# Graph attention by sorted prefix sums, with diagonal matrices from Pool, in place of the attention matrix

**Profiler page.** The page is one execution under the profiler, slowest core; times in us unless marked ns, Lnnn a source line. Parts: engine busy times, 40 slices in busy tenths (PEclk is TensorE's granted clock), DMA queues, the critical chain, the costliest instruction groups (busy, mean ns, idle before and its releaser), DMA issues.

```text
span 2084.6 us, 33464 instructions
## 1 busy us (share of the span) xinstructions
PE 2033.4 (98%) x12400; PEld 1302.1 (62%) x12400; DVE 1672.0 (80%) x2585; ACT 1225.6 (59%) x1437; POOL 84.9 (4%) x298
## 2 busy tenths in 40 slices
PE   3899999999999999999999999999999999999998
PEld 3754666655666656666656666556666556666553
DVE  6879888888788887888887878887878887888862
ACT  2456555665565665565665566665566665556642
POOL 1000000000000000000000000000000000000000
PEclk8999999999999999999999999999999999999999
DMA  4031223221223221222212222312232212222111
GB/s 162 21 112 41 102 92 111 101 89 62 101 91 111 101 75 67 107 94 110 102 61 80 93 108 101 111 45 97 91 111 101 108 44 101 91 111 101 71 42 71
DMA packets 61870, 186.94 MB, mean 90 GB/s; under 512 B 20113, under 2 KB 20113, under 8 KB 57745
## 3 DMA queue, kind: packets, MB, share of 16 engines
q1 hardware_dynamic: 59968, 186.02, 24.2%
q10 hardware_dynamic: 1872, 0.53, 0.2%
HBM read 119.02 MB, written 67.50 MB: 89 GB/s over the span
## 4 chain that ended last, share of the span: by engine, by line
PE 90%; DVE 6%; DMA 1%; ACT 1%; issue 1%; POOL 0%; ACTq 0%; DVEq 0%; POOLq 0%
PE psO L710 59%; PE psY L696 31%; DVE unused L550 2%; DVE att_f L570 1%; DVE att_sb L575 1%; DMA att_sb<-in_L_gnn_wk_dram 1%; DVE stats L450 1%; DMA rows<-ab_rows 0%; DVE y_sb L527 0%; PE psO L733 0%; DVE x_sb L590 0%; ACT rows L348 0%; DVE h_sb L472 0%; ACT rows L350 0%; DVE qmax L535 0%
## 5 line engine op out<-in xcount | busy, mean ns | idle before, releaser
L710 PE MATMUL psO<-att_sb,y_sb 128*128 128x512 f16 x6144 | 1333.8, 379 | 6.8 <-DVE x_sb L590 4.4
L710 PEld LDWEIGHTS psO<-att_sb,y_sb 128*128 128x128 f16 x6144 | 601.1, 98 | 727.6 <-DVE x_sb L590 6.4
L696 PE MATMUL psY<-w_sb,h_sb 128*128 128x257 f16 x5952 | 676.6, 276 | 4.9 <-DVE y_sb L527 4.7
L696 PEld LDWEIGHTS psY<-w_sb,h_sb 128*128 128x128 f16 x5952 | 670.7, 144 | 13.4 <-DVE y_sb L527 6.2
L550 DVE SCALAR_TENSOR_TENSOR unused<-rows,r_col 128x1024 bf16<-128x1024 f32 x256 | 313.6, 1281 | 53.1 <-ACT rows L350 53.1
L570 DVE SCALAR_TENSOR_TENSOR att_f<-rows,e_col,att_a 128x1024 f32<-128x1024 f32 x256 | 322.0, 1281 | 32.5 <-ACT att_a L361 32.2
L575 DVE TENSOR_TENSOR att_sb<-att_f,att_sb 128x1024 f16<-128x1024 f32 x256 | 311.2, 1225 | 21.6 <-ACT att_sb L366 21.6
L378 ACT ACTIVATE y_sb<-psY 128x514 f16<-128x514 f32 x256 | 153.4, 599 | 286.4 <-PE psY L696 286.1
L366 ACT ACTIVATE att_sb<-att_f 128x1024 f16<-128x1024 f32 x256 | 269.9, 1054 | 69.3 <-DVE att_f L570 59.8
L384 ACT ACTIVATE psO<-psO,bias,out_scale 128x512 f32<-128x512 f32 x256 | 186.1, 736 | 198.9 <-PE psO L710 198.9
L590 DVE TENSOR_TENSOR x_sb<-psO,x_sb 128x512 f32 (+1 forms) x256 | 170.3, 686 | 163.3 <-ACT psO L384 161.7
(11 more groups left out here) (54 smaller groups left out, 271.5 us busy)
## 6 DMA issues: line engine op xcount, KB each, us to landing
x_sb<-in_x_dram SPq DMA_DIRECT2D x128, 512.0 KB, 5.6
out_dram<-x_sb SPq DMA_DIRECT2D x128, 512.0 KB, 3.0
rows<-ab_rows SPq DMA_DIRECT2D x32, 1024.0 KB, 4.7
rows<-q_row SPq DMA_DIRECT2D x32, 512.0 KB, 3.4
att_sb<-in_adj_dram SPq DMA_DIRECT2D x4, 256.0 KB, 6.4
q_row<-qk_col SPq DMA_DIRECT2D x32, 4.0 KB, 1.4
ab_rows<-ab_col SPq DMA_DIRECT2D x32, 8.0 KB, 1.5
att_sb<-in_L_gnn_wq_dram ACTq DMA_DIRECT2D x1, 256.0 KB, 4.5
```

What stands on the lines that cost most here:

```text
L696: step = nc.tensor.matmul(psY[:, t % 2, j, 0:WB], h_of(b)[:, hp, c, t:N:NT], w_sb[:, wp, c, j * WB:(j + 1) * WB], start=(c == 0 and n == 0 ...
L710: step = nc.tensor.matmul(psO[:, g % OB, :], y_sb[:, par, yp, t, o * P:(o + 1) * P], att_sb[:, par, ap, t, half * MH:(half + 1) * MH], sta ...
```

**Starting point.**

- time: 2085.74 us
- profiled execution, span: 2084.6 us
- PE busy: 2033.4 us (98%)
- VectorE (DVE) busy: 1672.0 us (80%)
- ScalarE (ACT) busy: 1225.6 us (59%)
- GpSimd (POOL) busy: 84.9 us (4%)
- DMA moved: 186.94 MB, mean 90 GB/s

**Reference program.**

```python
# x (32, 512, 1024), adj (512, 512), all float32
h = maximum(layernorm(x, axis=-1), 0)                # per batch: C=512 x N=1024
q = einsum('c,bcn->bn', wq, h);  k = einsum('c,bcn->bn', wk, h)
scores = q[:, None, :] + k[:, :, None]               # m x n
scores = where(scores > 0, scores, 0.01 * scores)
att = softmax(scores, axis=-1)
agg = einsum('bcn,bmn->bcm', h, att)
out = x + relu(einsum('oc,bcm->bom', adj, agg) + bm[None, :, None])
```

**Change tried.** The attention matrix is no longer built. Row n of y is scattered by indirect DMA to its rank by q in HBM and read back in order; the running sums of exp(q) y before each rank and of exp(0.01 q) y after it are written as a table of 1025 rows; for each m the row at the count of q[n] > -k[m] is gathered by a second indirect DMA, and its two halves are scaled by a and b, added and turned to (o, m) on PE with diagonal matrices. Ranks are counted on VectorE, the table rows by a Sign with accumulation on ScalarE. A batch passes through four periods: h and y in period b-1, ranks and scatter in b, sums in b+1, gather and output in b+2. The loops are unrolled. Beside a start of the chain by two matmuls with weighted triangles ("seeds"), the core of the diff, as the code after has it on each engine:

More of the change, by code:

```diff
@@ L14, in preln_graph_attention_kernel @@
 ):
-    f32, f16, bf16, u32 = mybir.dt.float32, mybir.dt.float16, mybir.dt.bfloat16, mybir.dt.uint32
+    f32, f16, bf16 = mybir.dt.float32, mybir.dt.float16, mybir.dt.bfloat16
+    u32, i8 = mybir.dt.uint32, mybir.dt.int8
     ALU = mybir.AluOpType
@@ L48, in preln_graph_attention_kernel @@
     CT, OT, NT = C // P, O // P, N // P
[L49 to L53, removed]
+    XS = 4
     WC = O + 2
     WB = WC // 2
+    GROUPS = 2 * OT
     EPS = 1e-5
     SLOPE = 0.01
-    ATT_SCALE = 2.0 ** 15
-    Z_CAP = 80.0
     MIN_SCALE = 2.0 ** -120
     EXPONENT_BITS = 0x7F800000
-    q_dram = nc.dram_tensor("q_row", [N], f32).ap()
-    ab_dram = nc.dram_tensor("ab_rows", [2, N], f32).ap()
+    Z_CAP = 40.0
+    RW = O + 4
+    QC, U2C, U1C = O + 1, O + 2, O + 3
+    TW = 2 * RW
+    TIE = -(2.0 ** -60)
+    ysort = nc.dram_tensor("ysort", [N, RW], f32).ap()
+    tab = [nc.dram_tensor(f"tab{i}", [N + 1, TW], f32).ap() for i in range(2)]
     ctx = ExitStack()
@@ L77, in preln_graph_attention_kernel @@
         h_sb = sb("h_sb", [P, 2, CT, N], f16)
-        y_sb = sb("y_sb", [P, 2, 2, NT, WC], f16)
-        att_sb = sb("att_sb", [P, 2, 2, NT, N], f16)
-        w_sb = sb("w_sb", [P, 2, CT, WC], f16)
[L82 to L86, removed]
+        xn = sb("xn", [P, 2, N], f32)
+        yst = sb("yst", [P, NT, RW], f32)
+        tb = sb("tb", [P, NT, TW], f32)
+        gat = sb("gat", [P, NT, TW], f32)
+        qrow = sb("qrow", [P, N], f32)
+        tie = sb("tie", [P, 2 * N - P], bf16)
+        junk_d = sb("junk_d", [P, 2, N], i8)
+        junk_a = sb("junk_a", [P, 2, N], i8)
+        lu = sb("lu", [P, 2, NT, P], f32)
+        qd = sb("qd", [P, 2, NT // 2, P], f32)
+        w_sb = sb("w_sb", [P, 2, CT, WC], f16)
+        ident = sb("ident", [P, P], f32)
+        before = sb("before", [P, P], f32)
+        after = sb("after", [P, P], f32)
+        ones = sb("ones", [P, P], f32)
+        row0 = sb("row0", [1, RW], f32)
         stats = sb("stats", [P, CT, 2, 6], f32)
-        mean_var = sb("mean_var", [P, CT, 2], f32)
+        mean_var = sb("mean_var", [P, 2, CT, 2], f32)
+        rstd = sb("rstd", [P, 2, CT], f32)
+        shift = sb("shift", [P, 2, CT], f32)
         var_eps = sb("var_eps", [P, CT], f32)
@@ L97, in preln_graph_attention_kernel @@
         rs3 = sb("rs3", [P, CT], f32)
[L98 to L104, removed]
+        kcol = sb("kcol", [P, 2, NT], f32)
+        qmax = sb("qmax", [P, 1], f32)
+        nb = sb("nb", [P, 2, 2], f32)
+        zcol = sb("zcol", [P, 2, NT], f32)
+        rcol = sb("rcol", [P, 4, NT], f32)
+        rkf = sb("rkf", [P, NT], f32)
+        rank = sb("rank", [P, NT], u32)
+        ssum = sb("ssum", [P, 2, NT], f32)
+        ri = sb("ri", [P, 2, NT], u32)
+        dcol = sb("dcol", [P, 2], f32)
+        nu2 = sb("nu2", [P, NT], f32)
+        d1 = sb("d1", [P, NT], f32)
         den = sb("den", [P, NT], f32)
-        rden = sb("rden", [P, NT], f32)
-        ab_col = sb("ab_col", [P, 2, NT], f32)
+        bco = sb("bco", [P, NT], f32)
+        aco = sb("aco", [P, NT], f32)
         bias = sb("bias", [P, OT], f32)
@@ L151, in preln_graph_attention_kernel @@
         s_ydone = sem("y_done")
[L152 to L170, removed]
+        s_ev = sem("y_row_ready")
+        s_qd = sem("q_diagonals_ready")
+        s_qb = sem("q_spread")
+        s_qrow = sem("q_row_ready")
+        s_kc = sem("k_column_ready")
+        s_qm = sem("qmax_ready")
+        s_nb = sem("minus_qmax_ready")
+        s_z = sem("z_ready")
+        s_r = sem("r_ready")
+        s_u = sem("weights_ready")
+        s_rk = sem("rank_counted")
+        s_rank = sem("rank_ready")
+        s_sgn = sem("signs_summed")
+        s_ri = sem("table_row_ready")
+        s_scat = sem("rows_sorted")
+        s_rel = [sem(f"sorted_loaded{h}") for h in range(2)]
+        s_lu = sem("weighted_triangles_ready")
+        s_D = sem("weight_seeds_done")
+        s_C = sem("seeds_done")
+        s_Dr = sem("weight_seeds_summed")
+        s_nu = sem("minus_u2_ready")
+        s_r0 = sem("row0_ready")
+        s_ch = sem("sum_row_ready")
+        s_tabw = [sem(f"table_written{i}") for i in range(4)]
+        s_row0 = sem("row0_written")
+        s_gat = [sem(f"gathered{h}") for h in range(2)]
+        s_dn = sem("den_step")
+        s_den = sem("b_ready")
+        s_a = sem("a_ready")
+        s_diag = sem("diagonals_ready")
+        s_T = sem("transposed")
         s_relu = sem("relu_ready")
@@ L175, in preln_graph_attention_kernel, with is_batch, before_done, after_done @@
         block = ctx.enter_context(nc.Block())
[L177 to L218, removed]
+        def is_batch(b):
+            return 0 <= b < NB
+        PERIODS = range(-2, NB + 2)
+        def before_done(b, j):
+            return b * 2 * NT + max(1, 2 * j)
+        def after_done(b, j):
+            return b * 2 * NT + min(2 * j + 3, 2 * NT)
+        def rows_of(dram, first):
+            return dram[first:first + N, :].rearrange("(p j) c -> p j c", j=NT)
         @block.sync
@@ L223, in load_adj, with load_x @@
                 sp.dma_start(adj_f[:, o, :], adj[o * P:(o + 1) * P, :]).then_inc(s_adj[o], 16)
[L225 to L232, removed]
+            def load_x(b, o):
+                if b >= XS:
+                    sp.wait_ge(x_stored[o], 16 * (b - XS + 1))
+                sp.dma_start(x_sb[:, b % XS, o, :], x[b, o * P:(o + 1) * P, :]).then_inc(x_loaded[o][b % XS], 16)
@@ L238, in _ @@
             load_adj(3)
[L239 to L271, removed]
@@ L273, in _ @@
-            slots(sp, slot)
+            for b in range(1, XS):
+                for o in range(CT):
+                    load_x(b, o)
+            sp.wait_ge(s_const, 1)
+            for i in range(2):
+                sp.dma_start(tab[i][0:1, 0:RW], zero_row).then_inc(s_zero, 16)
+            sp.wait_ge(s_zero, 32)
+            for k in PERIODS:
+                xb, ob, cb, rb = k + 2, k - 2, k - 1, k
+                load = is_batch(xb) and xb >= XS
+                for i in range(4):
+                    if is_batch(ob):
+                        store(ob, i)
+                    if is_batch(cb):
+                        write_table(cb, i)
+                        if i == 0:
+                            write_row0(cb)
+                    if load and i >= 1:
+                        load_x(xb, i - 1)
+                    if is_batch(rb) and i >= 1:
+                        load_sorted(rb, i - 1)
+                if load:
+                    load_x(xb, 3)
+                if is_batch(rb):
+                    load_sorted(rb, 3)
@@ L278, in _ @@
         def _(pool):
-            nc.gpsimd.memset(ident, 0.0).then_inc(s_ident, 1)
+            nc.gpsimd.memset(ones[:, :], 1.0).then_inc(s_fill, 1)
+            nc.gpsimd.memset(tie[:, :], TIE).then_inc(s_fill, 1)
+            nc.gpsimd.memset(yst[:, :, 0:1], 1.0)
+            nc.gpsimd.memset(tb[:, :, O + 1:RW], 0.0)
+            nc.gpsimd.memset(row0[:, :], 0.0)
+            nc.gpsimd.memset(zero_row, 0.0)
             nc.gpsimd.memset(minus_half[:, :], -0.5)
@@ L336, in h_hi @@
                     act.wait_ge(s_rstd, b + 1)
[L337 removed]
+                if b * CT + o >= 2:
                     act.wait_ge(s_h, b * CT + (o - 1))
[L339 to L342 removed]
@@ L443, in _ @@
-            slots(act, slot)
+                nc.scalar.activation(xn[:, o % 2, :], x_sb[:, b % XS, o, :], ACT.Identity,
+                                     bias=shift[:, i, o:o + 1], scale=rstd[:, i, o:o + 1]).then_inc(s_xn, 1)
+                if o == 0 and b >= 1:
+                    act.wait_ge(s_ydone, b * NT)
+                nc.scalar.activation(h_sb[:, 0, o, :], x_sb[:, b % XS, o, :], ACT.Relu,
+                                     bias=shift[:, i, o:o + 1], scale=rstd[:, i, o:o + 1]).then_inc(s_hhi, 1)
@@ new lines, in relu @@
+            def relu(b, g):
+                o = g // 2
+                act.wait_ge(s_T, b * GROUPS + g + 1)
+                nc.scalar.activation(psT[:, g % 2, :], psT[:, g % 2, :], ACT.Relu, bias=bias[:, o:o + 1],
+                                     scale=out_scale[:, o:o + 1]).then_inc(s_relu, 1)
+            w_hi()
+            act.wait_ge(s_bias, 16)
+            for k in PERIODS:
+                rb, hb, ob, cb = k, k + 1, k - 2, k - 1
+                R, H, OO, CC = is_batch(rb), is_batch(hb), is_batch(ob), is_batch(cb)
+                if R:
+                    q_row(rb)
+                for o in range(CT):
+                    if H:
+                        h_hi(hb, o)
+                    if R and o == 0:
+                        weights(rb)
+                if R:
+                    r_exp(rb)
+                if CC:
+                    first_row(cb)
+                for t in range(3):
+                    if R:
+                        sign(rb, t)
+                    if H:
+                        y_row(hb, t)
+                for i in range(4):
+                    if OO:
```

(77 more changed lines are left out.)

590 lines of the change are left out of this document (230 added, 360 removed).

**Forecast.** PE bounded the kernel before; after, each batch would wait on one chain, mostly in Pool's queue. Its terms gave about 74 us per period; 31 x 74 plus about 140 us of filling and draining gave 2430 us, range 2200 to 2700.

**Outcome.** Slower: a run takes 32.1% more time than it did.

The kernel after took 2755.04 us (median of 4 runs, 2753.48 to 2759.68), the kernel before 2085.8 us beside it: the ratio is 1.3211, with a 95% interval of 1.3193 to 1.323. It is 669 us slower. The profiled execution has a span of 2752.5 us.

A forecast was written before the change was run, and what follows sets the result against it.

The forecast's parts named there:

- most of the chain Pool's: Each batch waits on one chain, most of it in Pool's queue, starting when y of the last batch is done.
- the length of the period: One batch period of the kernel after, summed along the chain: about 74 us, against 65.2 us per batch before.
- last eviction, q's diagonals and the triangles: Start of the chain: eviction 0.7 us, diagonals on Pool 1.2, weighted triangles on Pool 4.7.
- eight gathers (with the step to the next operation): Indirect transfers in Pool's queue, ahead of rstd: 8.2 us per period.
- h, four tiles: Behind rstd: two ScalarE passes of 1.23 us per tile plus a last 1.22 for the low part, about 11 us.
- small steps and four ranks: Later ranks behind h: four at 1.28 us with 2.5 us of small steps, 7.6 us.
- four scatters: Indirect transfers behind the ranks: 4.1 us, then 2.5 us landing, needed by y's row 0 with its single buffer.
- one eviction, six y tiles, eight turned groups: End of the chain: eviction 0.6 us, then y tiles and turned groups on PE, 16.4 + 14.4 us.
- One indirect transfer: Pool's time for one gather or scatter, estimated at the longest Pool operation seen before: 1.03 us.
- The prices of the matmuls: Float32 on PE at 225 ns per 128 columns: 16 seeds 14.4 us, 64 turning matmuls 14.4, spread of q 1.8.
- filling and draining: Time outside the 31 periods of 74 us: about 140 us.
- The way to the other side: Cheaper Pool operations cut 12 us, half of y and turns hidden: period about 57 us, 1910 us; faster had 0.13.

**Why the prediction was right in direction and too low.**

The main cause of the slowdown is a serial chain in each batch period that PE has to wait for, and a good part of it stands in Pool's in-order queue. The change took 1333.8 us of matmuls from PE and gave back 950 us of float32 ones for the seeds and the turning (457.4 + 492.6). Yet PE, 98% busy before, was 69% busy after: of a period of 84.4 us it worked 59.2, and in all it stood idle for 681 us ahead of y. The prediction had this mechanism, and the runs bear it out. With three quarters of the seed matmuls left out, 271 us of PE's work, the kernel took 2751.6 us in place of 2755.0. With the eight gathers of a batch taken from Pool's queue and copied by SyncE, the same number of bytes, it took 2538.0 us, and with the eight scatters copied by SyncE too 2465.4 us. These indirect transfers, 290 us, are the largest single piece shown. With rstd (the layer norm's scale, which the next h waits for) made ahead of the gathers and nothing else changed it took 2626.5 us. With that order, the scatter's hold on y's buffer split in halves and the turning one y tile later it took 2494.3 us. These two overlap with the pieces above and are not to be added to them.

The prediction called most of the chain Pool's. Its own terms do not add up to that, 20.8 of 74 us, nor does the trace: Pool's work is about 24 us of the period and its wait for sorted rows 5.65; y and the turning on PE are 34, h 11, the ranks with their small steps 7.5.

The time was given as 2430 us, at most 2700, and came to 2755. The step that failed is the length of the period, 74 us in the prediction and 84.3 in the trace: one wait was put at nothing without a reason, and the indirect transfers and the stretch of PE's work were sized too small. Term by term, from the end of one y to the end of the next (the last two rows ahead of the sum are read from the stretch before, 1304.55 to 1340.45 us, the others from 1340.45 to 1389):

| piece of the chain | predicted us | measured us |
|---|---|---|
| last eviction, q's diagonals and the triangles | 6.6 | 5.7 |
| wait for the sorted rows ahead of the second triangles | none | 5.65 |
| eight gathers (with the step to the next operation) | 8.2 | 10.2 |
| rstd | 2.6 | 3.3 |
| h, four tiles | 11 | 11.1 |
| small steps and four ranks | 7.6 | 7.5 |
| four scatters | 4.1 | 5.0 |
| their landing | 2.5 | 1.85 |
| one eviction, six y tiles, eight turned groups | 31.4 | 34.05 |
| sum | 74 | 84.35 |

- The wait for the sorted rows was left out, and it is the largest miss, 5.65 us. The prediction took the rows as there when Pool came for them. In fact their last load goes out on SyncE at 1344.81 us, behind the stores and table writes of the same period: it waited 2.1 us for the last table write to leave the buffer that it loads into, and landed 5.0 us after its issue. From 1325 to 1342 us the DMA share was 1.00 to 1.06. Whether the buffer, the order in SyncE's queue or the traffic sets this wait is open; it is read from the trace, and no run took it away.
- The last piece, 31.4 us predicted and 34.05 measured, was sized by rows of the kernel before, where PE was 98% busy and its granted clock 1.00 (from 1000 to 1065.2 us). After the 9.66 us that PE waited for the eviction its granted clock was 0.50, and the first tile took 5.34 us (4.1 to 5.3 in the other periods) in place of 2.85. With PE kept busy by idle matmuls through its waits the kernel took 2700.1 us, so this is worth about 55 us; the prediction had no term for it.
- One indirect transfer was put at 1.03 us. Pool was busy 0.93 to 1.0 us with most of them, but 0.30 us of issue lie between two, so eight took 10.2 and four 5.0 us.
- The prices of the matmuls held: a seed was put at 0.9 us and took 457.4 / 512 = 0.89; a turning matmul was put at 0.225 and took 492.6 / 2048 = 0.24. There is luck in that: the price was read from 16 transposes of the kernel before, with one record each, where a float32 matmul here has two.
- The sum for the small steps and four ranks, 7.6 us, came out at 7.5 by luck. The ranks took 6.4 in place of 5.1, since two of the four met Pool's 128 x 512 products and took 2.05 us each, and the small steps took 1 us in place of 2.5.
- h held. So did filling and draining, put at 140 us without a working: 2752.5 - 31 x 84.3 is 139.

The way to the other side named in the prediction, an indirect transfer at 0.4 us, 512-column operations at 0.5 us and half of the y tiles and turning under the chain, at 57 us for a period and 1910 us, did not come about: the operations took 1.05 us when nothing disturbed them. Nor is 57 us the sum of its terms: 74 less about 11 for Pool and 15.4 for half of y and the turning is about 48, below the 53 us that the prediction gave PE's own work. And even with all indirect transfers off Pool the kernel took 2465 us: outside the stretch of 33 us in which PE works without a gap the chain is still about 40 of the 75.1 us of a period.

Of the 669 us, 290 are thus shown to come from the indirect transfers in Pool's queue. What would be left if the wait for sorted rows and the hold on y's buffer went with them was not tried; the chain through them is read from the trace, not shown by a run.

**What to carry to other kernels.**

Work taken from a full engine pays only if its replacement does not put that engine behind a chain: write down, for one steady period, which instruction each queue must pass before the full engine can go on, and sum that chain with its landings and reloads, as here 84.4 us against 59 us of PE work. In an in-order queue the order counts as well as the load: work for the next batch that others wait for (rstd) should not stand behind transfers that are needed later, but also not where another engine's work makes it longer, as the ranks did here (6.4 us in place of 3.3). A single buffer that a late transfer reads from turns that transfer into a wait of the producer.

**What the runs showed of the hardware that was not expected.**

Pool and VectorE held each other up. With rstd made ahead of the gathers it met VectorE's rank counts (128 x 1024, two inputs in SBUF, 1.28 us), and four-element operations on Pool took 1.13 us in place of 0.20. Against Pool's 128 x 512 products in the kernel after both lost: the product took 2.01 us in place of 1.05, the rank 2.05 in place of 1.28. Between 900 and 2000 us every product that ran under a rank count, 26 in 13 periods, took 2.0 us, and every other product on Pool of that size 1.05. The Trainium skill, page "SBUF — State Buffer", section "Who interferes with whom", says that a VectorE instruction with two SBUF inputs contends with a GpSimd instruction that reads SBUF. The traces agree for Pool's arithmetic, by the numbers above.

For the issue of indirect transfers it is less plain. Some took up to 1.95 us in place of 0.94, and in the kernel after, between 900 and 2000 us, all of these fell under VectorE's low part of h, which has two SBUF inputs as well. But other issues under it took 1.0 us, and gathers issued while the rank counts ran took 0.93 to 1.23. What makes the long ones long is open.

PE's granted clock was 0.50 in the two stretches behind its long waits of 9.66 and 9.79 us, and 1.00 from 1313 to 1341 us, where PE had no gap. With idle matmuls in the waits the tile behind the first of them took 2.85 us in place of 5.34.
